# The start of a state-space scan: z pieces, first softplus and first projections reordered

## The diff under test

The unturned half of the projections of tiles 0 and 1 is issued as soon as its half of the normalised tokens is there, and the turned half after the turned copy. The turned copy is cut along another axis: ScalarE copies the first 16 rows of the image and then 6 more, VectorE the last 10, and ScalarE's part stands ahead of a table load. A group of four idle matmuls is gone. Softplus of tile 0 runs in halves of 512 tokens. The first subtraction for C stands ahead of the first product with B. The banks of z are dealt out anew: the piece in the third decay's bank comes third instead of last, and the last three copies stand behind that decay and the first C cast.

```diff
-WARM_START = [2, 1, 2, 4]
+WARM_START = [2, 1, 2]
+COL_CUT = 22
-z_banks = [dA_half(0), dA_half(1), half(crep, 0), half(crep, 1), work[:, :], spare[0]]
+z_banks = [dA_half(0), dA_half(1), spare[0], half(crep, 0), half(crep, 1), work[:, :]]
 # TensorE
-keep_warm(WARM_START[3], half(start[2], 0))
-pe.wait_ge(tn_done, 2)
-pe.wait_ge(col_done, 2)
-for j in range(DVE_TILES):
-    for h in range(2):
-        project(j, h, half(start[j], h))
+pe.wait_ge(tn_done, 1)
+project(0, 0, 0)
 pe.wait_ge(tn_done, 2)
+project(0, 1, 0)
+project(1, 0, 0)
+pe.wait_ge(col_done, 3)
+for h in range(2):
+    project(0, h, 1).then_inc(first_mm, 1)
+project(1, 1, 0)
+for h in range(2):
+    project(1, h, 1).then_inc(first_mm, 1)
-    pe.wait_ge(z_done, 3 + u)
+    pe.wait_ge(z_done, 4 + u)
     turn_tokens(u, half(crep, u))
 # ScalarE
+act.wait_ge(tn_done, 1)
+nc.scalar.copy(col_w[:, :, 0:HW // 2], tn_w[:, :, 0:HW // 2]).then_inc(col_done, 1)
+act.wait_ge(tn_done, 2)
+nc.scalar.copy(col_w[:, :, HW // 2:COL_CUT], tn_w[:, :, HW // 2:COL_CUT]).then_inc(col_done, 1)
 act.wait_ge(w_ld, 16 * 6)
...
 nc.scalar.preload_act_table_set("silu_and_others")
-act.wait_ge(tn_done, 2)
-nc.scalar.copy(col_w[:, HW // 2:, :], tn_w[:, HW // 2:, :]).then_inc(col_done, 1)
...
-    act.wait_ge(z_done, 2 * TILES if q == DA_RING - 1 else q + 1)
+    act.wait_ge(z_done, q + 1)
...
-nc.scalar.activation(e_sp, acc[:, :], ACT.Abs)            # then Exp and Ln, whole tiles
+for h in range(2):
+    nc.scalar.activation(half(e_sp, h), half(acc, h), ACT.Abs)   # then Exp, Ln by halves
 first_c(0)
 for u in range(2):
     copy_z(u)
 decay(0)
 decay(1)
-for u in range(2, 2 * TILES):
-    copy_z(u)
+copy_z(2)
 # beside(0), behind decay(2):
 cast_c(0, 0)
+for u in range(3, 2 * TILES):
+    copy_z(u)
 for u in range(2):
     take_tokens(u, half(crep, u))
 # VectorE
-dve.tensor_copy(col_w[:, 0:HW // 2, :], tn_w[:, 0:HW // 2, :]).then_inc(col_done, 1)
+dve.tensor_copy(col_w[:, :, COL_CUT:HW], tn_w[:, :, COL_CUT:HW]).then_inc(col_done, 1)
...
 # seven operations of softplus and dtx, each now once for h = 0 and once for h = 1; then
+dve.wait_ge(chi_done, 1)
+dve.tensor_tensor(cres[:, :], cres[:, :], cpart[:, 0, :], ALU.subtract).then_inc(csub_done, 1)
 dve.tensor_tensor(dBx[:, 0, :], dtx[:, 0, :], brep[:, 0, :], ALU.mult).then_inc(first_dBx, 1)
-dve.wait_ge(chi_done, 1)
-dve.tensor_tensor(cres[:, :], cres[:, :], cpart[:, 0, :], ALU.subtract).then_inc(csub_done, 1)
```

More of the change, by code:

```diff
@@ L243, in mamba @@
         exp_done = sem("m_exp_done")
+        half_exp = sem("m_half_exp")
+        half_rest = sem("m_half_rest")
+        half_ln = sem("m_half_ln")
+        half_dt = sem("m_half_dt")
+        half_dtx = sem("m_half_dtx")
         r_step = sem("m_r_step")
@@ L427, in convolve, with project @@
                 return mm
[L429 to L434, removed]
-            pe.wait_ge(tn_done, 2)
-            pe.wait_ge(col_done, 2)
-            pe.wait_ge(pad_set, 2)
-            for j in range(DVE_TILES):
-                for h in range(2):
-                    project(j, h, half(start[j], h))
+            def project(j, h, i):
+                return pe.matmul(half(start[j], h)[LO * i:LO * i + LO], w_ln[:, i, LO * j:LO * j + LO],
+                                 seq[:, i, PAD + HALF * h:PAD + HALF * (h + 1)], start=True, stop=True)
+            pe.wait_ge(pad_set, 2)
+            pe.wait_ge(tn_done, 1)
+            project(0, 0, 0)
+            pe.wait_ge(tn_done, 2)
+            project(0, 1, 0)
[6 more added lines that the diff above has]
+                project(1, h, 1).then_inc(first_mm, 1)
             pe.wait_ge(wln_done, BR)
@@ L470, in project_z @@
                     pe.wait_ge(taps_done, (TAPS - 1) * DVE_TILES)
-                elif 4 <= u < 2 * TILES:
-                    pe.wait_ge(bcs_done, 2 if u == 4 else 1)
+                elif u == 2 or u == 2 * TILES - 1:
+                    pe.wait_ge(bcs_done, 1 if u == 2 else 2)
                 elif u == 2 * TILES:
@@ L767, in _ @@
                 take_bc(0, h, spare[h])
[L768 to L772, removed]
+            for h in range(2):
+                act.wait_ge(dt_mm, h + 1)
+                nc.scalar.activation(half(e_sp, h), half(acc, h), ACT.Abs).then_inc(abs_done, 1)
+                act.wait_ge(abs_done, h + 1)
+                nc.scalar.activation(half(e_sp, h), half(e_sp, h), ACT.Exp, scale=-1.0).then_inc((half_exp, exp_done)[h], 1)
             act.wait_ge(tok_out, 16)
-            act.wait_ge(rest_done, 1)
-            nc.scalar.activation(dt[:, 0, :], e_sp, ACT.Ln, bias=1.0).then_inc(ln_done, 1)
+            for h in range(2):
+                act.wait_ge((half_exp, exp_done)[h], 1)
+                act.wait_ge((half_rest, rest_done)[h], 1)
+                nc.scalar.activation(half(dt[:, 0, :], h), half(e_sp, h), ACT.Ln, bias=1.0).then_inc((half_ln, ln_done)[h], 1)
             first_c(0)
@@ L1018, in _ @@
             tap_weights(1)
[L1020 to L1030, removed]
+            for h in range(2):
+                dve.wait_ge((half_exp, exp_done)[h], 1)
+                dve.tensor_scalar(half(r_sp, h), half(e_sp, h), 1.0, -1.0, ALU.add, ALU.add).then_inc((half_rest, rest_done)[h], 1)
+            for h in range(2):
+                dve.wait_ge((half_rest, rest_done)[h], 1)
+                dve.tensor_tensor(half(r_sp, h), half(e_sp, h), half(r_sp, h), ALU.subtract).then_inc((half_rest, rest_done)[h], 1)
+            for h in range(2):
+                dve.wait_ge((half_rest, rest_done)[h], 2)
+                dve.scalar_tensor_tensor(half(r_sp, h), half(acc, h), 0.0, half(r_sp, h), ALU.max, ALU.add).then_inc(
+                    (half_rest, rest_done)[h], 1)
+            for h in range(2):
+                dve.wait_ge((half_rest, rest_done)[h], 3)
+                dve.wait_ge((half_ln, ln_done)[h], 1)
+                dve.tensor_tensor(half(dt[:, 0, :], h), half(dt[:, 0, :], h), half(r_sp, h), ALU.add).then_inc(
+                    (half_dt, dt_done)[h], 1)
+            for h in range(2):
+                dve.wait_ge((half_dt, dt_done)[h], 1)
+                dve.tensor_tensor(half(dtx[:, 0, :], h), half(dt[:, 0, :], h), half(xh[:, 0, :], h), ALU.mult).then_inc(
+                    (half_dtx, dtx_done)[h], 1)
+            dve.wait_ge(chi_done, 1)
+            dve.tensor_tensor(cres[:, :], cres[:, :], cpart[:, 0, :], ALU.subtract).then_inc(csub_done, 1)
+            dve.wait_ge(half_dtx, 1)
             dve.wait_ge(dtx_done, 1)
```

## The program it belongs to

```python
def _mamba(tokens, p):                       # tokens [B, 1024, 96]
    tn = layernorm(tokens) * lw + lb
    xh, z = split(tn @ ipw.T)                # 192 each
    xh = silu(causal_conv4(xh) + cb)
    dt_low, Bm, Cm = split(xh @ xpw.T)       # 12, 16, 16
    dt = softplus(dt_low @ dtw.T + dtb)
    A = -exp(alog)
    # over the 1024 tokens, for 16 states:
    s = s * exp(dt * A) + (dt * xh) * Bm
    y = sum_over_states(s * Cm) + xh * dsk
    return (y * silu(z)) @ opw.T
x = x + x_gn * sigmoid(mean of the four branches)
# then full attention, and two neighbourhood-attention layers
```

## Where the time went without the edit

| what | value |
|---|---|
| timed runs, median of 3 | 571.39 us |
| profiled execution, own time | 572.96 us |
| span of its slowest core (core 2) | 571.1 us |
| spans of all cores | 560.6 to 571.1 us |
| medians of the dies (cores 0 to 3; 4 to 7) | 568.4; 562.2 us |
| TensorE busy | 492.0 us (86%) |
| VectorE busy | 424.8 us (74%) |
| GpSimd busy | 347.5 us (61%) |
| ScalarE busy | 293.6 us (51%) |

### Its profile

The page is one execution under the profiler, slowest core; times in us unless marked ns, Lnnn a source line. Parts: engine busy times, 40 slices in busy tenths (PEclk is TensorE's granted clock), DMA queues, the critical chain, the costliest instruction groups (busy, mean ns, idle before and its releaser), DMA issues. The chain is left out here.

```text
span 571.1 us, 6943 instructions; the slowest of 8 cores (560.6 to 571.1 us)
## 1 busy us (share of the span) xinstructions
PE 492.0 (86%) x2387; PEld 263.6 (46%) x2402; DVE 424.8 (74%) x421; ACT 293.6 (51%) x553; POOL 347.5 (61%) x229
## 2 busy tenths in 40 slices
PE   4896499999998976699979676988899999998996
PEld 3432233333333322255223222544776787786884
DVE  2467789999999988799999999997045437542462
ACT  1555764865474572574667344442035517762283
POOL 3147789599968899889959999993510024000400
PEclk9997599999999999799988999999899999998899
DMA  7326955968686974756947499961342000000000
GB/s 188 103 48 145 240 139 132 201 142 171 143 193 140 233 167 113 190 141 134 228 114 184 120 190 247 245 156 31 101 139 101 0 2 3 2 1 1 1 2 15
DMA packets 24323, 69.19 MB, mean 121 GB/s; under 512 B 6432, under 2 KB 8416, under 8 KB 24032
## 3 DMA queue, kind: packets, MB, share of 16 engines
q1 hardware_dynamic: 23392, 67.18, 48.8%
q0 software_dynamic: 896, 1.57, 1.4%
HBM read 66.05 MB, written 1.90 MB: 119 GB/s over the span
## 5 line engine op out<-in xcount | busy, mean ns | idle before, releaser
L934 POOL TENSOR_TENSOR m_dBx<-m_dtx,m_brep 128x1024 f32<-128x1024 f32 x95 | 221.8, 2359 | 29.1 <-DVE m_hst L1063 19.6
L511 PE MATMUL m_acc<-m_hst,ident 128*128 128x512 f32 x384 | 187.2, 612 | 8.0 <-DVE m_zs L1048 3.6
L727 ACT ACTIVATE m_dA<-m_dt,m_aneg 128x512 f32<-128x512 f32 x180 | 118.9, 684 | 111.2 <-DVE m_hst L1067 83.2
L1067 DVE TENSOR_TENSOR_SCAN m_hst<-m_dA,m_dBx 128x1024 f32<-128x1024 f32 x60 | 136.8, 2281 | 7.4 <-ACT m_dA L727 7.3
L511 PEld LDWEIGHTS m_acc<-m_hst,ident 128*128 128x128 f32 x384 | 73.1, 195 | 80.1 <-issue 53.1
L1043 DVE TENSOR_TENSOR m_hst<-m_hst,m_crep 128x1024 f32<-128x1024 f32 x84 | 100.7, 1199 | 3.1 <-PE m_crep L494 3.0
L494 PE MATMUL m_crep<-m_cpart,m_pick 128*128 128x512 bf16 x153 | 48.8, 394 | 44.3 <-DVE m_hst L1043 33.1
L1622 POOL COPY t_xw<-t_xnp 97x100 f32<-97x100 f32 (+2 forms) x66 | 15.9, 294 | 101.3 <-DVE t_xnp L1748 101.3
L494 PEld LDWEIGHTS m_crep<-m_cpart,m_pick 128*128 128x128 bf16 x168 | 11.6, 98 | 99.0 <-DVE m_hst L1043 56.6
L1074 DVE TENSOR_TENSOR_SCAN m_hst<-m_dA,m_hst,m_dBx 128x512 f32<-128x512 f32 x30 | 38.5, 1283 | 2.6 <-ACT m_dA L727 1.6
L1070 DVE TENSOR_TENSOR_SCAN m_hst<-m_dA,m_dBx 128x512 f32<-128x512 f32 x30 | 36.5, 1216 | 0.0
(11 more groups left out here) (275 smaller groups left out, 714.2 us busy)
## 6 DMA issues: line engine op xcount, KB each, us to landing
m_brep<-bc SPq DMA_DIRECT2D x192, 256.0 KB, 5.2
m_dAx<-bc SPq DMA_DIRECT2D x24, 256.0 KB, 5.9
t_table<-in_table SPq DMA_DIRECT2D x1, 1526.0 KB, 9.4
m_cw<-in_convw SPq DMA_DIRECT2D x2, 672.0 KB, 7.6
t_table<-in_table SPq DMA_DIRECT2D x1, 1045.5 KB, 11.6
m_brep<-in_x SPq DMA_DIRECT2D x2, 384.0 KB, 3.8
m_cres<-m_bcs SPq DMA_DIRECT2D x6, 128.0 KB, 2.8
feat<-m_fe SPq DMA_DIRECT2D x4, 192.0 KB, 2.5
```

The source lines that it names most:

```text
L511: mm = pe.matmul(half(acc, h), ident[:, :], half(hst[:, g % H_RING, :], h), start=s == 0, stop=s == NS - 1)
L727: nc.scalar.activation(dA_half(q), half(dt[:, i % DT_RING, :], h), ACT.Exp, scale=aneg[:, t, j, s:s + 1]).then_inc(dA_done, 1)
L934: pool.tensor_tensor(dBx[:, g % B_RING, :], dtx[:, i % DTX_RING, :], brep[:, g % R_RING, :], ALU.mult).then_inc(dBx_done, 1)
L1067: dve.tensor_tensor_scan(out, dA[:, a:a + L], inp, 0.0, ALU.mult, ALU.add).then_inc(scan_done, 1)
```

## Expected

The prediction took one chain up to the second scan, then 96 steps paced by nearly full VectorE and GpSimd. Gains of 2.2 + 0.3 + 0.9 = 3.4 us turn 571.4 into 568.0 us, range 564.8 to 570.8.

## Timing with the edit

Faster: a run takes 0.53% less time than it did.

| | before | after |
|---|---|---|
| timed, median of 20 runs each | 573.12 us | 568.86 us |
| ratio of the times | | 0.9947, 95% interval 0.9926 to 0.9969 |
| profiled execution, own time | 572.96 us | 569.07 us |
| span of its slowest core | 571.1 us (core 2) | 567.3 us (core 3) |

Ratios and mean spans leave out disturbed runs, the medians do not. 0.9947 of 571.39 us is 568.4 us, 3.0 us less.

A forecast was written before the change was run, and what follows sets the result against it.

The forecast's parts named there:

- The sum: Forecast total of the three gains on the chain up to the second scan: 2.2 + 0.3 + 0.9 = 3.4 us.
- The start: From complete tokens to the first projected pair: ready near 24.1 instead of 26.33, counted as 2.2 us.
- three of eight projections, 0.48 us each, are done by about 23.1: Step at the projection: price taken from 1.94 us for four, first pair then ready near 24.1.
- Softplus in halves: Tile 0's softplus: VectorE begins its last part about 0.8 us earlier; 0.3 us counted, given the waits for gathers and B.
- The 2.81 us of waiting for B: Ahead of the second scan: waiting for serial loads of B, a reason to count only 0.3 us.
- The hole of ScalarE: 4.71 us idle ahead of the sixth z copy: falls behind third decay and cast, 0.9 of a possible 3 us.
- The forecast's rival: Last z copies wait for TensorE, hole lands there, second cast some 5 us later, near 573 us; no separate chance.

## Looking back

### Why the prediction was right, and where its terms were not

The forecast was 568.0 us, 3.4 us less; measured were a ratio of 0.9947 and so about 3.0 us less. The main cause is the one that it put first, the earlier start of the projections. With the cut of the turned copy, the early unturned projections and the dropped idle matmuls alone the kernel took 568.87 us, a ratio of 0.9962 (0.9936 to 0.9988) and the median of the whole change. Everything but these took 571.47 us, a ratio of 0.9964 (0.9926 to 1.0003), so the time of the slowest core does not tell the two apart. The mean span over all cores and runs does: it fell by 2.4 us with the start alone and by 0.8 us with the rest alone. The sum came out near what was measured, in part by luck: its terms were off in both directions.

**The start was put at 2.2 us, worked out on core 2; it is 1.5 us on a core whose clock holds, and 2.7 us in the mean of the cores.** From the tokens' first write to the last B, C and dt rows (the B rows below) took 21.0 us before on four cores and takes 19.5 to 19.9 us now on all. The step that failed is "three of eight projections, 0.48 us each, are done by about 23.1", that is 0.95 us behind the complete tokens. The 0.48 us came from four projections in 1.94 us, but these ran in pairs, the row branch in one half of TensorE's columns and the column branch in the other. The timeline cut to about the same length, first of before, then of after (core 2):

```profile
24.39 1.08 PE L432 MATMUL m_acc<-m_seq,m_w_ln 97*64 97x512 f32 x4 [1.73 <-issue]
```

```profile
20.05 1.04 PE L435 MATMUL m_acc<-m_seq,m_w_ln 97*64 97x512 f32 x2
```

Four records of a pair take 1.08 us, two records of a projection that goes alone take 1.04 us. A lone unturned projection costs as much as a pair, so those issued early fill slots that their partners would have had for nothing: the first pair was ready 2.7 us behind the tokens, not the 1.9 us that were forecast. The Trainium skill, "TensorEngine Tiling (Array Packing)", Key Properties, states that "Tiles operate independently"; these two rows agree.

So the 1.5 us come from the turned copy. It ends 0.69 us behind the tokens on core 2, where it was 2.17 before. From its end to ScalarE's taking the pair it was 2.08 us before on the four cores whose clock held and is 2.02 or 2.03 us now on all eight: the early projections shortened that by 0.06 us at most. They do fill the gap of TensorE that the next paragraph is about. This is read from the rows; no kernel had the copy or the early projections alone.

**A cost that the forecast did not see made up for it.** Before, TensorE stood idle for 1.7 to 2.9 us ahead of the projection, and on four of the eight cores (0, 1, 5 and 7) the granted clock then fell from 1.00 to 0.50, which is 1.2 instead of 2.4 GHz, while the projections ran. The second tile's projections on core 0, then on core 2, where the clock stayed (both before):

```profile
25.09 3.61 PE L432 MATMUL m_dA<-m_seq,m_w_ln 97*64 97x512 f32 x8
```

```profile
26.14 1.92 PE L432 MATMUL m_dA<-m_seq,m_w_ln 97*64 97x512 f32 x8
```

Those four cores needed 22.7 to 25.5 us to the B rows. After, with no such gap, the clock was 1.00 on all eight and they need 19.5 to 19.9 us. With the gap cut to between 0.4 and 1.6 us by three more idle matmuls, and nothing else changed, the clock held on all eight as well. The Trainium skill, "TensorE: Matmul & The Clock Gate", Part 1, states that the array runs at 1.2 GHz after idling and at 2.4 GHz when busy; the two levels agree with 0.50 and 1.00 here. By itself this is too small to show in the time of the slowest core: 571.34 us with those three matmuls, a ratio of 0.9988 (0.9961 to 1.0015). A smaller part of the same kind is that the turned copy no longer stands behind ScalarE's wait for the last weights, 1.03 us on core 1 before.

**Softplus in halves was to bring VectorE forward by 0.8 us and the time by 0.3; it brings the first scan forward by 1.1 us and the time, as far as shown, by nothing.** Behind the B rows the first scan comes after 11.2 us instead of 12.3 in the mean of the cores. What follows is clearest on the die without ScalarE's hole, an idle stretch of up to 6 us in all at the z copies that falls on the cores of one die. There the first product with C comes 20.1 us behind the B rows, before and after alike. The timeline of core 4, first before, then after:

```profile
53.94 3.50 DVE L1082 TENSOR_TENSOR m_cres<-m_cres,m_cpart 64x1024 f32<-64x1024 f32 x1
53.99 2.35 POOL L934 TENSOR_TENSOR m_dBx<-m_dtx,m_brep 128x1024 f32<-128x1024 f32 x1
57.47 1.22 DVE L1070 TENSOR_TENSOR_SCAN m_hst<-m_dA,m_dBx 128x512 f32<-128x512 f32 x1
```

```profile
48.12 1.97 POOL L901 DMA_INDIRECT m_fe<-tok,m_idx  x1 [0.30 <-issue]
...
51.62 1.27 DVE L1104 TENSOR_TENSOR m_cres<-m_cres,m_cpart 64x1024 f32<-64x1024 f32 x1
...
53.93 2.35 POOL L947 TENSOR_TENSOR m_dBx<-m_dtx,m_brep 128x1024 f32<-128x1024 f32 x1
...
56.31 1.22 DVE L1092 TENSOR_TENSOR_SCAN m_hst<-m_dA,m_dBx 128x512 f32<-128x512 f32 x1 [3.42 <-POOL m_dBx L947]
```

Before, VectorE's second subtraction for C ran beside GpSimd's second product, took 3.50 us and set the second scan. Now it is done ahead of the product in 1.27 us, and VectorE waits 3.42 us for the product instead. That product stands behind sixteen gathers of tokens (the last ends at 53.5 on core 3 and the product begins at 53.6), and these end later than before: in the mean of all cores 15.1 us behind the B rows, where it was 13.9 before and 14.4 with the start alone, as one of the last ones takes up to 2.0 us instead of 0.95 (on core 4 the first row of after above). With the z order and the earlier C subtraction alone it is 15.3 us, so the delay comes with these two even where softplus runs on whole tiles; why that gather takes longer is open. The forecast had named the gathers and cut its term for them, not far enough. The 2.81 us of waiting for B that it named beside them stand ahead of GpSimd's third product, not of the second. No kernel had softplus in halves alone: with it, the z order and the C subtraction the mean span fell by 0.8 us, without it by 1.0.

**The hole of ScalarE was counted at 0.9 of a possible 3 us.** Before, it held back the third decay and the first cast. It kept its moment, as forecast: in after it lay behind these two on each of cores 0 to 3, 3.8 to 6.0 us in all. There the stretch from the B rows to the first product with C fell from 24.3 to 22.8 us; with the z order and the earlier C subtraction alone it was 21.8 us on the die that had the hole. But with these alone the time was 571.46 us, a ratio of 0.9982 (0.9951 to 1.0012): the size of 0.9 us is neither shown nor refuted in time. The forecast's rival, which was to eat the gain, was a hole that lands on ScalarE's wait for TensorE between the z copies and makes the second cast some 5 us later than before. It did not come: on core 3 the copies waited 6.04 us and the second half of the second scan 3.81 us for its decay, but the second cast came 22.3 us behind the B rows, and before it was 22.2 us on that core. The waits for TensorE there are 0.20 and 0.27 us.

**Some of an earlier start can be lost later.** From the first product with C to the end of the last scan it was 324.1 to 327.9 us before and 323.5 to 330.7 us after, the longest on core 4, where GpSimd waited 8.7 us in all for late loads of B on this way (1.7 us on the same core before). In the mean it was 325.2 us before, 325.2 us with the start alone and 325.5 us with the three more idle matmuls, but 326.9 us after, 326.1 us with everything but the start and 326.2 us with the z order and the C subtraction alone. So the z order may give back about 1 us there; from one execution each this is not shown. The scatter among cores is as large as the gain, which is why one execution's slowest core does not measure it.

What causes the hole stays open. In each of the six profiles it lies on all or most cores of one die and on none of the other, on ScalarE alone, between the z copies and the turned tokens, and the trace names no releaser of this core. No kernel was made to find its source.

### What to carry to other kernels

Before a row's mean is used as the price of one instruction, look at whether it ran beside another: the half of a pair that is issued early saves nothing if its partner must still come alone. A gap of TensorE ahead of a short stretch can cost more than the gap itself (behind one of 1.73 us core 0 lost 1.7 us more at the lower clock), and not on every core, so look at the granted clock of that stretch core by core. An earlier link is worth only what the next join lets through: here the first scan came 1.1 us earlier and met GpSimd's product, which stood behind gathers that had become 1 us longer.

### What was not expected of the hardware

- After TensorE's gap ahead of the projection the granted clock fell on 9 of 24 cores and on the other 15 not, though their programs are the same up to there; of cores with a gap of 1.73 us ahead of the projection, core 0 fell and core 2 did not.
- Two projections in two halves of TensorE's columns take the time of one: four records in 1.08 us, two in 1.04 us.
- ScalarE's hole changes the die with the profile (cores 0 to 3 in two, 4 to 7 in four) and its place among the z copies with the core: ahead of the fourth copy on core 0 before, ahead of the sixth on core 2.
- VectorE's second subtraction for C took 1.22 to 1.28 us where it was done ahead of GpSimd's second product or began over 0.5 us before it. On the 14 cores of the six profiles where it ran beside that product it took 1.6 to 3.5 us and ended 1.1 us behind it.
